# GpSimd applies the layer norms and splits the row maxima; scores contract over all 128 rows; the order uses other weights

### What is the reference?

```python
x = L0_attn_x                                   # (2, 1024, 128)
xn = layernorm(x)
h = xn                                          # 4 transformer layers, 16 heads of 8
for l in range(4):
    y = ln(h, ln1_w[l], ln1_b[l])
    scores = (q @ k.T + rel_shift((q + u) @ r.T)) * 8 ** -0.5     # causal
    h = h + softmax(scores) @ v @ Wo[l].T + bo[l]
    y = ln(h, ln2_w[l], ln2_b[l])
    h = h + gelu(y @ W1[l].T + b1[l]) @ W2[l].T + b2[l]
x = x + h + dense(xn)                           # weights plus a low-rank term
xn = layernorm(x)
x = x + attention(xn) + mixture_of_experts(xn)  # 16 heads of 64, causal; 8 experts, top 2
```

### What was edited?

GpSimd subtracts the mean and multiplies by the root for all 80 norm tiles, in place of VectorE. It also splits each unit's maxima into two bf16 parts (MS) before TensorE transposes them, now as bf16; VectorE then only copies the result. The score matmuls contract over 126 (A) and 128 (B) rows in place of 96 and 98: the maximum's rows move to the last two, the rows between are set by VectorE (PAD, twelve memsets of 32 rows by 2048 words: zeros for queries, minus ones for keys). The scheduler's weights and its assumed durations for the moved work change. The diff, cut:

```diff
-PROWS = [(0, 24, 24), (24, 16, 64), (40, 10, 88)]
+PROWS = [(0, 24, 24), (24, 16, 64), (40, 8, 88)]
 STACK_LOADS = 2 * len(QROWS) - 1 + len(KROWS)
 KDOT = 96
-KMAX = KDOT + 2
+MAXROW = P - 2
+ONE2 = struct.unpack("f", struct.pack("I", 0xBF80BF80))[0]
...
-TICK = 0.02
-URGENCY = {"A": 1.42, "B": 1.89, "PV": 3.32, "T": 3.07, "E": 0.46, "M": 2.26, "M2": 1.92, "S": 0.74, "EX": 2.58,
-           "TP": 2.57, "CV": 1.6, "XA": 1.05, "XT": 2.7, "UP": 1.54, "DN": 0.52, "ROUTE": 2.71, "WT": 2.15,
-           "Y": 0.29}
-FIRST = 1.0
+TICK = 0.032
+URGENCY = {'A': 1.46, 'B': 1.89, 'PV': 3.32, 'T': 1.51, 'E': 0.46, 'M': 4.64, 'M2': 0.97, 'S': 0.67, 'EX': 2.51, 'TP': 2.42, 'CV': 1.24, 'XA': 1.05, 'XT': 3.24, 'UP': 2.24, 'DN': 0.35, 'ROUTE': 2.68, 'WT': 1.94, 'Y': 0.29}
+FIRST = 0.576
 FIRST_STEPS = ("N1", "L1", "Q", "KV", "S1T", "S1", "S1R", "S2", "S2R", "SW", "SR")
-HEAD_START = {"T": 0.12, "X": 0.45, "O": 0.07, "N2": 0.55, "L2": 0.42, "F1": 0.6, "F2": 0.21, "N1": 0.37,
-              "L1": 0.07, "KV": 0.09, "M": 0.28, "E": 1.01, "S": -0.41, "EX": 0.3, "CV": -0.2, "XA": 0.42,
-              "XT": -0.33, "UP": 0.03, "DN": -0.19, "ROUTE": -0.75, "WT": -0.07, "Y": -0.29}
+HEAD_START = {'T': 0.35, 'X': 0.45, 'O': 0.06, 'N2': 1.2, 'L2': 0.37, 'F1': 0.55, 'F2': 0.17, 'N1': 0.38, 'L1': -0.01, 'KV': 0.09, 'M': 0.29, 'E': 1.97, 'S': -0.41, 'EX': 0.73, 'CV': -0.2, 'XA': -0.6, 'XT': -0.68, 'UP': -0.12, 'DN': -0.19, 'ROUTE': -0.76, 'WT': -0.06, 'Y': -0.86}
 TILED = {"PV": 1, "S": 2, "CV": 3}
-RETILE = 0.1
+RETILE = 0.08
...
-        step(("N1", k), u, [("DVE", .75)], first)
+        step(("N1", k), u, [("Pool", .6)], first)
...
+        step(("PAD", 0, c), .15 + c, [("DVE", 3.6)], [("PAD", 0, c - 1)] if c else [])
+        step(("PAD", 1, c), 4, [("DVE", 1.8)], [("M2", 3 + c)])
...
-        step(("AX", c), u, [("DVE", 1.3), ("Pool", .9)], [("SX", c)])
+        step(("AX", c), u, [("Pool", .6), ("DVE", .7), ("Pool", .9)], [("SX", c)])
...
-                    deps += [(("POSR", l, c), 3.0)]
+                    deps += [(("POSR", l, c), 3.0), ("PAD", l, c)]
...
-        step(("M", u), 0, [("DVE", .12), ("PE", .11)], [(("A", u, i), .1) for i in range(len(items))], "bank")
-        step(("M2", u), 0, [("DVE", .6), ("DGE", 1.1)], [("M", u)])
+        step(("MS", u), 0, [("DVE", .16), ("Pool", .6)], [(("A", u, i), .1) for i in range(len(items))])
+        step(("M", u), 0, [("PE", .06)], [("MS", u)], "bank")
+        step(("M2", u), 0, [("DVE", .25), ("DGE", 1.1)], [("M", u)])
...
-        step(("N2", k), 0, [("DVE", .55)], [("O", k)])
+        step(("N2", k), 0, [("Pool", .6)], [("O", k)])
...
+        mxs = sb("mxs", [P, ABUF, 2, GH * TPC], BF16)
+        nm = sb("nm", [2 * GH * TPC, ABUF, P], BF16)
...
                     emptied(sp, ("M", u))
+                    if l == 0 and g == 0:
+                        sp.wait_ge(s(f"rows_set0_{c}"), 2)
                     for x in range(2):
-                        row = KMAX - 2 + x
-                        load(qst[row:row + 1, c, g * GH:(g + 1) * GH].rearrange("p h (i t) -> p (h i) t", t=P), nm[:, u % ABUF, x, :],
+                        row = MAXROW + x
+                        load(qst[row:row + 1, c, g * GH:(g + 1) * GH].rearrange("p h (i t) -> p (h i) t", t=P), nm[x * GH * TPC:(x + 1) * GH * TPC, u % ABUF, :],
                              f"maxrow_in{u % ABUF}")
...
+                if kind in ("O", "F2"):
+                    ln_rstd(step, step[1], 1e-6 if kind == "O" or step[1] < NK - NC else 1e-5)
+                if kind == "MS":
+                    u = step[1]
+                    n = MSTEP[step]
+                    if u in COMBINED:
+                        pool.wait_ge(s("max_ready"), COMBINED[u] + 1)
+                    else:
+                        all_emptied(pool, [("A", u, i) for i in range(len(a_items(UNITS[u][1])))])
+                    if u >= ABUF:
+                        filled(pool, ("M", u - ABUF))
+                    mx = mxa[:, u % ABUF].rearrange("p h i -> p (h i)")
+                    pool.tensor_scalar(mxs[:, u % ABUF, 0], mx, 1.0, None, ALU.mult).then_inc(s("max_parts"), 1)
+                    pool.wait_ge(s("max_parts"), 2 * n + 1)
+                    pool.tensor_tensor(mxs[:, u % ABUF, 1], mx, mxs[:, u % ABUF, 0], ALU.subtract)\
+                        .then_inc(s("max_parts"), 1)
+                if kind in ("AX", "N1", "N2", "NR"):
+                    pool.wait_ge(s("ln_rstd"), STATS_OF[step] + 1)
+                    src, dst = {"AX": (h, h), "NR": (res, xn)}.get(kind, (h, xn))
+                    for t in tiles(step[1]):
+                        pool.tensor_scalar(dst[:, t, :], src[:, t, :], mv[:, t, 0:1], rstd[:, t:t + 1],
+                                           ALU.subtract, ALU.mult).then_inc(s("ln_done"), 1)
                 if kind in ("SX", "AX"):
                     ln_rstd(step, step[1], 1e-5 if kind == "SX" else 1e-6)
-                if kind in ("O", "F2"):
-                    ln_rstd(step, step[1], 1e-6 if kind == "O" or step[1] < NK - NC else 1e-5)
                 if kind == "NB1":
                     l, c = divmod(step[1], NC)
                     weights(pool, l)
...
                     b = take_bank(pe, step)
                     whole = w // CW * CW
                     for y in range(n):
                         head = g * GH + first + y
                         out = b[:, y * w:(y + 1) * w]
-                        queries = qst[0:KDOT, c, head, x * P:(x + 1) * P]
+                        queries = qst[0:MAXROW, c, head, x * P:(x + 1) * P]
                         if whole:
                             mm = pe.matmul(out[:, 0:whole].rearrange("p (j t) -> p j t", t=CW), queries,
-                                           kst[0:KDOT, l % 2, k0 // CW:(k0 + whole) // CW, head, :],
+                                           kst[0:MAXROW, l % 2, k0 // CW:(k0 + whole) // CW, head, :],
                                            start=True, stop=w > whole or not diagonal)
                         if w > whole:
                             mm = pe.matmul(out[:, whole:w], queries,
-                                           kst[0:KDOT, l % 2, (k0 + whole) // CW, head, 0:w - whole],
+                                           kst[0:MAXROW, l % 2, (k0 + whole) // CW, head, 0:w - whole],
                                            start=True, stop=not diagonal)
                         if diagonal:
...
                     mm.then_inc(s("bank_full"), 1)
                 if kind == "M":
                     u = step[1]
-                    if u in COMBINED:
-                        pe.wait_ge(s("max_ready"), COMBINED[u] + 1)
-                    else:
-                        all_emptied(pe, [("A", u, i) for i in range(len(a_items(UNITS[u][1])))])
-                    b = take_bank(pe, step)
-                    pe.transpose(b[0:GH * TPC, 0:P], mxa[:, u % ABUF].rearrange("p h i -> p (h i)"), ident[:, :])\
-                        .then_inc(s("bank_full"), 1)
+                    pe.wait_ge(s("max_parts"), 2 * (MSTEP[("MS", u)] + 1))
+                    b = take_bank(pe, step)
+                    pe.transpose(b.bitcast(BF16)[0:2 * GH * TPC, 0:P], mxs[:, u % ABUF].rearrange("p x m -> p (x m)"),
+                                 identb[:, :]).then_inc(s("bank_full"), 1)
...
                         mm = pe.matmul(scores[n % 2][:, r, 0:w],
-                                       kst[0:KMAX, l % 2, st // TPC, g * GH + r, st % TPC * P:(st % TPC + 1) * P],
-                                       qst[0:KMAX, c, g * GH + r, CW - w:CW],
+                                       kst[:, l % 2, st // TPC, g * GH + r, st % TPC * P:(st % TPC + 1) * P],
+                                       qst[:, c, g * GH + r, CW - w:CW],
                                        start=not diagonal or r % 2 == 0, stop=not diagonal)
...
-            def ln_apply(step, k, src, dst):
-                dve.wait_ge(s("ln_rstd"), STATS_OF[step] + 1)
-                for t in tiles(k):
-                    dve.tensor_scalar(dst[:, t, :], src[:, t, :], mv[:, t, 0:1], rstd[:, t:t + 1],
-                                      ALU.subtract, ALU.mult).then_inc(s("ln_done"), 1)
...
+                if kind == "PAD":
+                    _, u, c = step
+                    for tile, value in (((qst[KDOT:, c], 0.0),) if not u else ()) + ((kst[KDOT:, u, c], ONE2),):
+                        dve.memset(tile.rearrange("p h t -> p (h t)").bitcast(F32), value)\
+                            .then_inc(s(f"rows_set{u}_{c}"), 1)
                 if kind == "SX":
                     dve.wait_ge(s(f"x_in{step[1]}"), 16)
                     ln_stats(step, step[1], h)
                 if kind == "AX":
-                    ln_apply(step, step[1], h, h)
                     dve.wait_ge(s("ln_done"), TPC * (NORMED[step] + 1))
                     ln_stats(step, step[1], h)
-                if kind in ("N1", "N2"):
-                    ln_apply(step, step[1], h, xn)
-                if kind == "NR":
```

(23 more changed lines are left out.)

### What does the profiler show before the change?

The page is one execution under the profiler, slowest core; times in us unless marked ns, Lnnn a source line. Parts: engine busy times, 40 slices in busy tenths (PEclk is TensorE's granted clock), DMA queues, the critical chain, the costliest instruction groups (busy, mean ns, idle before and its releaser), DMA issues.

```text
span 932.2 us, 19062 instructions; the slowest of 8 cores (924.6 to 932.2 us)
## 1 busy us (share of the span) xinstructions
PE 824.1 (88%) x7464; PEld 529.5 (57%) x7464; DVE 606.5 (65%) x1492; ACT 500.5 (54%) x729; POOL 119.7 (13%) x166
## 2 busy tenths in 40 slices
PE   2678899899998998999997999998799999889998
PEld 2445455346565665566664556665455557455576
DVE  5567668785467777786775887767687523466432
ACT  2125366216766675656664666565466664466622
POOL 4211013001102211110130211012000000000000
PEclk8679799859999999999998999999899999899999
DMA  8655212400301341212134040220300111000020
GB/s 191 140 92 111 60 49 56 98 1 3 72 7 47 78 78 32 47 42 38 47 70 85 2 77 28 53 92 27 53 1 2 42 40 57 0 2 1 3 78 18
DMA packets 34584, 47.08 MB, mean 51 GB/s; under 512 B 5914, under 2 KB 28592, under 8 KB 31536
## 3 DMA queue, kind: packets, MB, share of 16 engines
q1 hardware_dynamic: 34496, 45.87, 22.5%
HBM read 36.02 MB, written 9.57 MB: 49 GB/s over the span
## 4 chain that ended last, share of the span: by engine, by line
PE 67%; DVE 17%; ACT 6%; DMA 5%; issue 4%; SPq 1%; POOL 0%; DVEq 0%; ACTq 0%; POOLq 0%
PE ctxb L1032 12%; PE scores L1010 11%; PE bank L979 10%; DVE mxa L1331 4%; PE scores L1061 4%; PE bank L1070 3%; DMA qst<-nm 3%; DVE mxb L1331 3%; PE bank L988 2%; PE bank L951 2%; PE scores L1016 2%; PE scores L1174 2%; ACT prob L825 2%; PE bank L1198 2%; PE bank L1183 2%
## 5 line engine op out<-in xcount | busy, mean ns | idle before, releaser
L825 ACT ACTIVATE prob<-scores 128x1024 f32<-128x1024 f32 x320 | 287.6, 937 | 196.2 <-PE scores L1010 118.8
L1331 DVE TENSOR_REDUCE mxa<-bank 128x1 f32<-128x512 f32 (+3 forms) x352 | 208.9, 634 | 75.6 <-PE bank L988 74.3
L979 PE MATMUL bank<-kst,qst 96*128 96x512 bf16 (+1 forms) x640 | 202.9, 361 | 19.2 <-DVE nm L1349 8.0
L1010 PE MATMUL scores<-qst,kst 98*128 98x256 bf16 (+1 forms) x1280 | 192.4, 268 | 16.2 <-DMA qst<-nm 11.8
L1331 DVE TENSOR_REDUCE mxb<-bank 128x1 f32<-128x512 f32 x256 | 164.8, 682 | 40.8 <-PE bank L979 40.0
L1032 PE MATMUL ctxb<-prob,vst 128*9 128x256 f32 (+1 forms) x2560 | 155.6, 362 | 0.6
L1010 PEld LDWEIGHTS scores<-qst,kst 98*128 98x128 bf16 x1280 | 121.3, 100 | 58.1 <-DMA qst<-nm 13.3
L979 PEld LDWEIGHTS bank<-kst,qst 96*128 96x128 bf16 x640 | 62.8, 101 | 83.4 <-DVE mxb L1331 18.9
L988 PE MATMUL bank<-identb,bmask 128*128 128x128 bf16 x512 | 105.5, 233 | 0.0
L1032 PEld LDWEIGHTS ctxb<-prob,vst 128*9 128x9 f32 x2560 | 54.8, 90 | 73.5 <-issue 29.5
L1016 PE MATMUL scores<-bmask,identb 128*128 128x256 bf16 x256 | 67.1, 277 | 0.0
(11 more groups left out here) (188 smaller groups left out, 1068.3 us busy)
## 6 DMA issues: line engine op xcount, KB each, us to landing
scr<-parts SPq DMA_DIRECT2D x16, 576.0 KB, 4.0
qst<-scr SPq DMA_DIRECT2D x16, 384.0 KB
kst<-scr SPq DMA_DIRECT2D x96, 64.0 KB
qst<-scr SPq DMA_DIRECT2D x32, 128.0 KB
wall<-in_moe SPq DMA_DIRECT2D x14, 256.0 KB, 2.8
wall<-in_wall SPq DMA_DIRECT2D x4, 576.0 KB, 5.6
qst<-scr SPq DMA_DIRECT2D x32, 64.0 KB
qst<-nm SPq DMA_DIRECT2D x128, 2.0 KB
```

Source lines behind the costliest of these rows:

```text
L825: act.activation(prob[:, e % PBUF, :, 0:w], scores[n % 2][:, :, 0:w], ACT.Exp, scale=SCALE0).then_inc(s("scores_free"), 1)
L979: mm = pe.matmul(out[:, 0:whole].rearrange("p (j t) -> p j t", t=CW), queries, kst[0:KDOT, l % 2, k0 // CW:(k0 + whole) // CW, head, :], s ...
L1010: mm = pe.matmul(scores[n % 2][:, r, 0:w], kst[0:KMAX, l % 2, st // TPC, g * GH + r, st % TPC * P:(st % TPC + 1) * P], qst[0:KMAX, c, g * ...
L1331: ins = dve.tensor_reduce(out, bank_of(step)[:, 0:n * w].rearrange("p (h t) -> p h t", h=n), AX_X, ALU.max)
```

### How fast was the old version?

| | us |
|---|---|
| median of 3 runs (lowest, highest) | 935.76 (933.31, 936.01) |
| the profiled execution's own time | 933.96 |
| its span on the slowest core, core 1 | 932.2 |
| spans of the 8 cores | 924.6 to 932.2 |
| mean granted TensorE clock, core 1 | 0.947 |

### What did the forecast say?

TensorE was taken to bound the kernel where the change acts, VectorE only short stretches. Waits 8 to 12, transposes 3 to 6 and order some 5 us sum to 16 to 23 less, memsets taking back 2 to 4: 918 us, 895 to 940.

### What happened to the run time?

Run time went down by 1.6%.

The kernel with the change takes 919.78 us (median of 4 runs, 919.01 to 920.37) against 934.53 us before (4 runs): ratio 0.9843, 95% interval 0.9819 to 0.9867, so 1.6% faster. Some executions of every kernel run with the cores of one die at a lower granted clock and take longer; all times here are of the others. The profiled execution took 919.01 us; its span is 917.2 us on the slowest core, core 3, against 932.2 us. The mean granted clock of the slowest core was 0.947 before and is 0.968 now.

What follows compares the result with a forecast made beforehand.

Steps and rivals of the forecast that it cites:

- TensorE bounds the kernel, VectorE only short stretches: Between 250 and 500 us TensorE is busy 230 of 250 us; VectorE bounds stretches such as 186 to 210 us.
- The new order gives some 5 us: If the stretch at 186 to 210 us, where only A runs, is filled with B and PV, some 5 us less.
- Work taken from VectorE gives back 8 to 12 us: TensorE's shorter waits for split maxima ahead of A (8 us), smaller such waits and norm waits return 8 to 12 us.
- the one-pass transposes 3 to 6: Transposing the maxima in one pass may save 3 to 6 us.
- 20 to 35: VectorE is freed of 20 to 35 us net, of which only what TensorE waits for counts.
- 12 to 26 us of memsets: The twelve memsets add an estimated 12 to 26 us to VectorE (2048 words at 0.5 to 1 ns), mostly early.
- The rows cost and save nothing unless they alter the clock: Score matmuls on TensorE: 279 ns over 98 rows, 277 over 128, so no cost or saving unless the clock alters.
- The memsets take back 2 to 4 us: At the start, where VectorE also paces, the memsets take back 2 to 4 us of the saving.
- GpSimd's queue as the way to a slower kernel: Norms and B's maxima arrive late behind GpSimd's splits, TensorE's clock drops: 948 us; slower by over 0.3% had chance 0.21.

### Why the forecast time held and its reasons mostly did not

The main cause of the 1.6% is the order of the steps, and nearly that alone. (A gives the scores whose row maxima VectorE takes; the maxima are transposed and stored for B, the scores that ScalarE exponentiates; PV multiplies them by the values.) With the old kernel's own instructions (norms and maxima on VectorE, fp32 transposes, 96 and 98 rows, no memsets) put in the new list of steps, the program took 920.9 us, ratio 0.985 (0.983 to 0.987); the whole change took 919.8 us, ratio 0.984 (0.982 to 0.987). The old list leaves a burst of A steps with little between them: from 163 to 210 us VectorE reduces scores for 32.7 of 46.6 us, ScalarE works 8.8 us and TensorE's clock averages 0.71, between its levels of 1.2 and 2.4 GHz. Twice later it puts B so early that TensorE stands still until B's maxima have landed (3.6 and 3.7 us), with the clock at 0.85 and 0.89 around it. After the change ScalarE works 23.2 us from 163 to 210 us and the clock is 0.96; behind the start one such wait is left, of 3.3 us. (With the old instructions in the new list ScalarE works 24.0 us there and the clock is 0.89.) From the first to the last exponential the time falls from 698.4 to 652.7 us. It loses 25.3 us ahead of the first one and 5.4 us behind the last, and 15.0 us are left.

That 918 us was forecast and 919.8 measured is largely luck, since the terms behind it were wrong both ways. Point by point:

- *TensorE bounds the kernel, VectorE only short stretches.* This held, and much of the gain lay in the worst of the short stretches, 186 to 210 us, which the forecast named. It did not name the two stops of TensorE for maxima that had not landed.
- *The new order gives some 5 us.* This term was mis-sized most: the order is worth 14 us by itself (920.9 against 934.9 us), and that is a balance: with the old instructions in the new list, 42 us are won between the first and the last exponential, 25 lost ahead of the first and 3 behind the last.
- *Work taken from VectorE gives back 8 to 12 us, the one-pass transposes 3 to 6.* Here the step failed. With the norms back on VectorE the kernel took 919.5 us against 919.8; with norms, maxima and transposes all back (96 and 98 rows and no memsets in both), 920.9 against 919.3 us, with overlapping ranges. The waits for maxima did not set the time: with the old instructions in the new list TensorE waited 15.5 us for the split maxima ahead of A, after the change 6.4 us, and the time was the same within 1.6 us. For norms it waited longer, 25.7 us on GpSimd against 14.1 on VectorE before. The transposes did get shorter, 273 to 223 ns, but that is 3 us over 64 of them, and only some 1.6 us of all this shows in the time. VectorE is busy 19 us less after the change; the forecast said 20 to 35, where its own terms (45 us moved away, 12 to 26 us of memsets added) give 19 to 33.
- *The rows cost and save nothing unless they alter the clock.* The matmul indeed stayed as long (274 ns over 128 rows, 277 over 98 in the same list), but the clock was altered: with 96 and 98 rows in the same list, with the same memsets, the kernel took 927.0 us, 7.2 more, and the granted clock from 46 to 100 us was lower (0.66 to 0.74 over the eight cores, against 0.71 to 0.78), as it was from 100 to 210 us (0.91 to 0.94 against 0.94 to 0.98). The Trainium skill, page "TensorE: Matmul & The Clock Gate", section "What's actually happening", has the gate set the clock by how busy TensorE has been recently. The trace agrees in part: after the change the clock is lower where TensorE has less to do (0.77 from 46 to 100 us on the slowest core, where it is busy 33 of 54 us; 1.00 from 210 to 489 us, where it is busy 264 of 280), but from 186 to 210 us before the change the profile has it busy 21.8 of 23.6 us at a clock of 0.60. In the pair of runs with full and with fewer rows, only the rows in use and the place of the maxima's rows differ. That all 7.2 us came through the clock is not shown.
- *The memsets take back 2 to 4 us.* They took 7.7 us: without them, and with 96 and 98 rows in both, 919.3 against 927.0 us. At 1.77 us each they lie in the upper half of the estimate of 12 to 26 us for all (21.2 us), and four of them stand on the chain before 11 us; without the twelve the first exponential starts nearly 6 us earlier (mean of the eight cores). Rows and memsets together come to nothing.
- *GpSimd's queue as the way to a slower kernel.* It showed in small: the first maxima, reduced from 46 us on, are split from 60.1 us on, behind GpSimd's longer split operations, and a norm tile takes 0.80 us in place of 0.34. The Trainium skill, page "GPSIMD Engine Reference", introduction, calls the Vector engine roughly twice as fast at ordinary elementwise work; 802 against 340 ns is 2.4 times. But with the norms back on VectorE the time is unchanged, as the first exponential then starts 5.6 us later (mean of the eight cores of a profiled execution) and the rest is shorter by as much. The first exponential, which starts 25 us later than before the change, is mostly not GpSimd's doing: it starts at 80.0 to 86.2 us with norms and maxima on VectorE in the new list, at 84.1 to 87.3 us with the whole change and at 57.8 to 61.4 us before. The new list puts the first transposes of maxima behind A of the second chunk of 256 tokens on TensorE (at 69.7 us, long after the split; before at 47.4) and their stores behind the fourth chunk's store and loads in SyncE's queue (issued at 75.9 us, before at 50.3).

Step by step, from old to new, the runs read 934.9 us; 920.9 with the new list; 919.3 with the norms and maxima moved as well; 927.0 with the memsets; 919.8 with the full rows. So 918 us was a sum of terms that erred both ways: 9 to 16 us too much for the moved work, 9 too little for the order, 7 us for the rows not counted, and 4 to 6 too little for the memsets.

What stays open: how much of the 46 us the low clock cost by itself and how much the lack of overlap did, since the burst of A has both at once; TensorE is busy 31 us less between the first and the last exponential and idle 15 us less, but the two were not tried apart. The moved work was never tried in the old list, so it is shown to be worth little in the new one only. Nor was the late start taken away from the new list.

### What carries over to other kernels?

When a change moves work and replans the order at once, run the old instructions in the new order first: here that gave nearly the whole gain, 14 of 15 us, and showed the moved work to be worth some 1.6 us in that order, within the spread. Scheduler weights do not carry over without the durations they were fitted with (the new weights on the old kernel took 961.7 us against 934.8, the old ones on the new kernel 945), so keep the list, not the weights. Look for stretches where one engine is idle in the middle of a kernel that is busy on average: a list that filled such stretches (in the worst, ScalarE worked 19% of 47 us) was worth 14 us, and norms of 28 us taken off VectorE nothing.

### What did the hardware show unexpectedly?

Contracting over 126 and 128 rows in place of 96 and 98, the added query rows being zeros, in the same list of steps, left the matmul's mean duration nearly as it was (274 against 277 ns) and went with a higher granted clock early in the kernel: 0.71 to 0.78 against 0.66 to 0.74 over the eight cores from 46 to 100 us, 0.94 to 0.98 against 0.91 to 0.94 from 100 to 210 us. The kernel took 7.2 us less. One profiled execution of each shows the clock, and the place of the maxima's rows differed too. A memset by VectorE of 32 partitions by 2048 words took 1.765 us, 0.86 ns a word.
